# One unit of V's projection moved out of the fifth step of an attention and mixture-of-experts kernel, all later units one step later

**Profiler page.** How to read it: one execution, slowest core, us unless ns; L and a number is a source line. 1 busy time by engine, 2 the same in 40 slices (tenths; PEclk the granted TensorE clock), 3 DMA queues, 4 the chain that set the end, 5 groups by cost and what they waited for, 6 DMA issues and landing times.

```text
span 311.8 us, 7437 instructions
## 1 busy us (share of the span) xinstructions
PE 273.2 (88%) x2784; PEld 228.6 (73%) x2784; DVE 233.8 (75%) x634; ACT 227.3 (73%) x429; POOL 105.5 (34%) x140
## 2 busy tenths in 40 slices
PE   7889899999999999999899999979688039999970
PEld 7668678788787788787788787868467039999960
DVE  2789976757878988787898977698748415889980
ACT  4599786888888688888868879868646108787860
POOL 6042211321134141434613223643152500454552
PEclk9999999999999999999999999999999659999996
DMA  6779999950000000000000000000010153655510
GB/s 197 212 204 351 296 274 275 266 131 0 2 3 0 2 2 1 21 11 9 2 2 0 3 19 9 11 2 0 3 35 3 35 188 128 197 197 197 186 35 1
DMA packets 31719, 27.36 MB, mean 88 GB/s; under 512 B 1771, under 2 KB 25270, under 8 KB 31684
## 3 DMA queue, kind: packets, MB, share of 16 engines
q1 hardware_dynamic: 30404, 24.75, 28.7%
q0 software_dynamic: 1248, 2.14, 2.1%
q10 hardware_dynamic: 32, 0.01, 0.0%
HBM read 9.46 MB, written 11.78 MB: 68 GB/s over the span
## 4 chain that ended last, share of the span: by engine, by line
PE 69%; DVE 15%; ACT 7%; issue 4%; SPq 2%; POOL 1%; DMA 1%; POOLq 0%; DVEq 0%; ACTq 0%
PE ps_work L989 7%; PE ps_scores L1043 7%; PE ps_scores L1239 6%; PE ps_work L990 6%; PE ps_work L991 6%; PE ps_scores L1037 5%; PE ps_work L984 4%; PE ps_ctx L1072 4%; PE ps_ctx L1074 3%; PE ps_ctx L1073 3%; DVE p_lo L669 3%; PE ps_scores L1250 3%; PE ps_work L1025 2%; PE ps_proj L1250 2%; PE ps_proj L989 2%
## 5 line engine op out<-in xcount | busy, mean ns | idle before, releaser
L420 POOL TENSOR_SCALAR_AFFINE_SELECT probs<-probs 128x512 f32<-128x512 f32 x64 | 46.4, 747 | 133.5 <-ACT probs L497 133.4
L497 ACT ACTIVATE probs<-ps_scores,log_factor 128x1024 f32<-128x1024 f32 x64 | 54.3, 900 | 15.4 <-PE ps_scores L1037 15.3
L669 DVE TENSOR_TENSOR p_lo<-probs,p_hi 128x1024 f16<-128x1024 f32 x64 | 60.0, 980 | 3.6 <-ACT p_hi L504 3.5
L504 ACT CAST p_hi<-probs 128x1024 f16<-128x1024 f32 x64 | 50.2, 837 | 0.0
L1043 PE MATMUL ps_scores<-w2T 64*128 64x256 f32 x256 | 50.2, 389 | 0.0
L1072 PEld LDWEIGHTS ps_ctx<-v_hi,p_hi 128*128 128x128 f16 x384 | 34.7, 98 | 15.4 <-issue 9.8
L1037 PEld LDWEIGHTS ps_scores<-w2T 64*128 64x128 f32 x256 | 35.5, 186 | 13.2 <-issue 11.6
L1072 PE MATMUL ps_ctx<-v_hi,p_hi 128*128 128x65 f16 x384 | 38.4, 195 | 6.0 <-DVE p_lo L669 3.2
L482 ACT ACTIVATE w2T<-ps_work,small 128x512 f32<-128x512 f32 x64 | 40.8, 694 | 2.5 <-PE ps_work L991 2.4
L1037 PE MATMUL ps_scores<-w2T 64*128 64x128 f32 x256 | 42.0, 284 | 0.0
L591 ACT ACTIVATE w2n<-ps_scores,w1n 128x128 f32<-128x128 f32 x92 | 26.2, 367 | 19.2 <-PE ps_scores L1239 18.2
(11 more groups left out here) (183 smaller groups left out, 647.9 us busy)
## 6 DMA issues: line engine op xcount, KB each, us to landing
slots<-fill SPq DMA_DIRECT2D x4, 2244.0 KB, 21.8
w1n<-wb SPq DMA_DIRECT2D x23, 259.0 KB, 2.4
w2n<-in_L_ffn_w_dram SPq DMA_DIRECT2D x1, 2048.0 KB, 15.0
w2n<-slots SPq DMA_DIRECT2D x23, 66.0 KB, 2.0
x_all<-in_L_attn_states_dram SPq DMA_DIRECT2D x1, 768.0 KB, 8.5
wb<-in_L_attn_Wq_dram SPq DMA_DIRECT2D x2, 256.0 KB, 3.5
wb<-in_L_attn_Wk_dram SPq DMA_DIRECT2D x2, 256.0 KB, 3.8
wb<-in_L_attn_Wv_dram SPq DMA_DIRECT2D x2, 256.0 KB, 4.4
```

Of the source, the lines that this page charges most:

```text
L420: pool.affine_select(out=v, in_=v, compare_op=ALU.is_ge, fill=0.0, base=0, pattern=[[0, 4], [1, P]], channel_multiplier=-1).then_inc(probs ...
L497: act.activation(probs[:, g % 2, cols], ps[:, cols], ACT.Exp, scale=DH ** -0.5, bias=log_factor[:]).then_inc(exp_done, 1)
L504: act.copy(p_hi[:, g % 2, cols], probs[:, g % 2, cols]).then_inc(p_hi_ready, 1)
L669: dve.tensor_tensor(p_lo[:, g % 2, cols], probs[:, g % 2, cols], p_hi[:, g % 2, cols], ALU.subtract).then_inc(probs_ready, 1)
```

**Old kernel.**

| what | value |
|---|---|
| time, median of 3 runs (lowest to highest) | 314.15 us (312.58 to 315.93) |
| the profiled execution's own time | 313.84 us |
| its span | 311.8 us |
| TensorE busy | 273.2 us (88%) |
| VectorE busy | 233.8 us (75%) |
| ScalarE busy | 227.3 us (73%) |
| mean granted clock of TensorE | 0.969 |

**Computes.**

```python
def proj(W, bias):
    y = jnp.tanh(states @ W + bias)
    return y.reshape(b, s, h, d).transpose(0, 2, 1, 3)
q, k, v = (proj(Wq, bq), proj(Wk, bk), proj(Wv, bv))
alpha = jnp.einsum('bhqd,bhkd->bhqk', q, k) / jnp.sqrt(jnp.float32(d))
alpha = jnp.where(causal, alpha, jnp.finfo(jnp.float32).min)
alpha = jax.nn.softmax(alpha, axis=-1)
ctx = jnp.einsum('bhqk,bhkd->bhqd', alpha, v)
ctx = ctx.transpose(0, 2, 1, 3).reshape(b, s, h * d)
return jnp.tanh(ctx @ Wo + bo)
```

**Change tried.** Of the table that says which units of V a step projects, the entry of step 4 loses unit 8, and the formula for the later steps is moved by one: step k projects unit k+3 where it projected k+4. Unit 31, the last one, so comes in step 28 instead of step 27. `bank_plan`, ScalarE and VectorE read the same table, so tanh, split and banks follow.

```diff
@@ -33,8 +33,8 @@
     if k < 0:
         return (0, 1)
     if k < 5:
-        return ((2, 3), (4,), (5,), (6,), (7, 8))[k]
-    return (k + 4,)
+        return ((2, 3), (4,), (5,), (6,), (7,))[k]
+    return (k + 3,)
```

**Forecast.** The prediction took TensorE to be the limit through the attention stage. Three waits of 1.4 us less 1.7 us won in step 4 gave 2.5 us more, so 316.6 us, with a range of 313.8 to 318.8 us.

**Outcome.** The kernel now needs 1.5% more time.

| kernel | median | lowest to highest | executions |
|---|---|---|---|
| before | 313.37 us | 312.42 to 315.93 us | 4 |
| after | 322.79 us | 316.40 to 325.47 us | 4 |

The ratio after to before is 1.0149, with a 95% interval of 1.0077 to 1.0222. It leaves out the two longest of the four executions, those with the lowest mean granted clock: the four spans of 314.7, 318.6, 323.5 and 323.7 us go with mean clocks of 0.965, 0.954, 0.940 and 0.938.

What follows compares the result with a forecast made beforehand.

Steps and rivals of the forecast that it cites:

- The gain in step 4: Step 4, without unit 8: the output projection follows the first unit of V sooner, making the step about 1.7 us shorter.
- The three waits: Steps 13, 21 and 29: the context waits for the fourth unit's split behind p_lo, about 1.4 us more in each.
- The sum at full clock: Whole kernel: 1.4 + 1.4 + 1.4 less 1.7 gives 2.5 us more, so 316.6 us; no clock term was named.
- The price of an idle wait: Attention stage: a stall of TensorE is lost time, counted as about 1.4 us in each of steps 13, 21 and 29.
- The way to the other side: Steps 12, 20 and 28: VectorE, relieved earlier, arrives sooner, contexts wait for nothing new, only step 4's gain stays: 312.5 us.

**Why the prediction was right, and what it left out.**

The main cause of the loss: the fourth unit of V, now projected one step later, is split behind p_lo, so the context of groups 12, 20 and 28 waits for it. Each of the three contexts starts 1.46 us later (with TensorE idle for 2.02 us), which outweighs the 1.69 us that the fifth step wins. In many executions TensorE's clock also falls to half behind the wait, for 6.8 us in the trace: with the waits filled by additional matmuls the median was 316.45 us, without them 322.73 us.

- **The gain in step 4: right.** It was put at 1.7 us. The output projection now follows the unit of V after 0.23 us instead of 1.92 us, so 1.69 us are won. With a second unit of V given to step 8, so that all later steps had their old units, the kernel took 313.87 us against 313.27 us before (ratio 1.0001, interval 0.9951 to 1.0051): step 8 paid the gain back.
- **The three waits: right, in place and in size.** They were put at about 1.4 us each in steps 13, 21 and 29, with none in steps 9, 17 and 25. The trace shows three waits of TensorE's matmuls for v_lo, the lower half of the split, and no others; behind the start of p_lo the context comes 1.46 us later than before in each. With a second unit given to step 16 instead, and the old units behind it, steps 21 and 29 had their old idle times back (0.56 and 1.25 us) and step 13 alone kept 2.02 us.
- **The sum at full clock: right.** 3 x 1.46 less 1.69 is 2.7 us, and 2.5 were forecast. With the idle time of the three waits filled by additional matmuls, so that the clock held, the kernel took 316.45 us (315.73 to 317.33) against 313.27 us, ratio 1.0085 with an interval of 1.0042 to 1.0127: 3.18 us more, a little above the forecast. That 316.45 us lies so close to the forecast 316.6 us is in part luck, since the forecast counted from a time before of 314.15 us, 0.88 us above the one measured along with the filled kernel. The changed kernel itself had single executions of 316.13 and 316.15 us, with a mean clock of 0.966.
- **The price of an idle wait: too small.** The prediction took a stall of TensorE for what it lasts. In the traced execution the way from p_lo of step 12 to that of step 28, with two waits in it, was 9.28 us longer, or 4.64 us for each: 1.46 us of wait and 3.18 us more while TensorE, behind the wait, worked at 1.2 GHz for 6.8 us. The kernel with filled waits, at full clock, paid 1.59 us for each on the same way, so that 3.05 us of the 4.64 go to the clock. Measured together, the changed kernel without filling had a median of 322.73 us and the filled one 316.45 us: 6.28 us go to the clock. That is also why the ratio of the two kernels, 1.0149, lies above the forecast 1.008, and why the median of 322.79 us lies outside the range of 313.8 to 318.8 us. The ratio, which makes 318.0 us of the 313.37 us before, lies in it, but by luck as far as the clock goes: no term of the sum stood for it.
- **The way to the other side: did not come.** VectorE was to reach steps 12, 20 and 28 early enough to hide the split. p_lo of step 12 did start 1.27 us earlier, but TensorE came earlier by as much: the projections ahead of the context started at 98.75 instead of 100.03 us.

The Trainium skill's page "TensorE: Matmul & The Clock Gate", in its section "What's actually happening", tells of two states of the clock, throttled by default and released by activity. The trace agrees: its windows read 1.00 and 0.50 on either side of a mixed one. The section "HAM oscillation — how this bites in real kernels" describes a kernel in which each wait for data lets the clock fall, so that the next piece of work starts at half rate. Here the falls stand behind waits too, and filling the waits of 2.02 us takes away those behind them. But the work behind such a wait doesn't start at half rate here: it starts at full clock, which falls 0.3 to 2.1 us later in the traces.

Open: why some executions of the changed kernel are short. Every wait of 2.01 or 2.02 us that was traced, eight in four executions, had a fall behind it; that there were none in the executions of 316 us is read from their mean clock of 0.965 or 0.966 alone, and the traced execution of 315.63 us, with one such wait, had a fall of 3.4 us at a mean of 0.964. The kernel before has some longer executions as well, up to 316.93 us at a mean clock of 0.961, so falls may come without the change too; those executions were not traced.

**To carry over.**

Ahead of moving work in a schedule, look for the operation that needs several pieces at once, and for the piece that comes last: the slack is counted from there, and it is gone as soon as the last piece stands behind the work that was critical until now. On TensorE an idle gap in an otherwise full stretch costs more than its own length if the clock falls behind it, so read the granted clock in windows behind every new wait; a spread of the times that goes with the mean clock is the sign of it. Where such a gap can't be avoided, additional matmuls of about the length of the gap may help: they held the clock behind it here, and lowered the median by 6.28 us where three gaps were filled; with a single one filled no clear gain was left (316.84 against 317.73 us).

**What was not expected of the hardware.**

- After an idle gap of 2.02 us TensorE resumed at full clock, and its granted clock fell to 0.50 only 0.3 to 2.1 us later (worked out from windows of 0.5 us with the levels 1.00 and 0.50), for 6.8 us in three of the four traces and for about 3.4 us in one, although the engine was busy all that time.
- A gap of 1.77 us in step 31, in a run that had one late unit and its wait filled, was followed by such a fall too, of 3.4 us. Gaps in the same step of 1.70 us in the kernel before and of 1.78 us in the changed kernel with its three waits filled were not (the first line is of the kernel before, whose clock was 1.00 from 212 to 236 us; the second and the window behind it are of the filled one), so the length of the gap alone doesn't tell:

```profile
220.70 0.20 PE L1072 MATMUL ps_ctx<-v_hi,p_hi 128*128 128x65 f16 x1 [1.70 <-DVE p_lo L669]
...
224.37 0.19 PE L1076 MATMUL ps_ctx<-v_hi,p_hi 128*128 128x65 f16 x1 [1.78 <-DVE p_lo L669]
224.00:228.00 4.00, 3.35 (x53) 2.81 (x54) 2.10 (x6) 2.08 (x4) 1.31 (x2) 1.00 0.00 0
```

- With eight additional matmuls of 92 columns (16 in the trace's count), 1.92 us in all, the clock held in all three places in the traced execution; the mean clock of the six executions was 0.966 to 0.971.
